# A recommendation tower on one core: the embedding products as small matmuls, one per sample, on column tiles

## The chip, the core and the metric

The kernel runs on one core of a Trainium2 chip. The metric is the time of one execution on the device in microseconds (us); of several runs the median is given. One further execution was recorded by the profiler; the rows below come from that one.

## The reference

A batch of 2048 samples. Each sample has a dense vector of 128 numbers and 26 ids, each of which selects a row of 128 numbers from its own table. With `e` the 26 rows of a sample, cut to what matters:

```python
sd = einsum('bfd,bd->bf', e, dense)          # each row times the dense vector
ss = einsum('bfd,bgd->bfg', e, e)            # all rows times all rows
pairs = ss[:, iu, ju]                        # the 325 with f < g
h = concatenate([dense, sd, pairs, dense], axis=1)
h = maximum(h @ W_top1 + b_top1, 0)          # 607 -> 512
h = maximum(h @ W_top2 + b_top2, 0)          # 512 -> 256
y = h @ W_top3                               # 256 -> 1
```

All numbers are float32.

## The kernel before

The batch is worked through in eight halves `k` of 256 samples, each in two tiles `t` of 128. Every engine has its own program, written out in order, and waits on semaphores.

GpSimd issues the gathers (line 359): for each tile one indirect DMA for each of the 18 larger tables, 128 rows at a time, into `emb[:, t]`. The index for the gathers of the next half is put in place by VectorE once the tile has been read. The eight tables of 1000 rows are kept on the core instead: VectorE makes one-hot vectors (line 804), some of them ahead of time between its other work, and TensorE looks the rows up by matmul (`hot`, line 389), in a high and a low part.

TensorE turns the gathered rows (`turn`, line 408, in five groups of four or two tables), and ScalarE or VectorE copies them from PSUM into `embT`, which holds for each sample, along the free dimension, 32 columns of 128 numbers: the dense vector, the 26 rows, and five columns of zeros. The products of a tile are made by `gram(k, t)`: eight banks of PSUM columns in turn over four banks (`DOTS_PS`, two of them called hot_ps, two dots_ps), four matmuls into each. A matmul takes four samples at once (`SPG`): 122 columns of `embT` stand still, 4 x 26 move, and of the 16 blocks that come out the four on the diagonal are wanted. Block `s` lies on partitions 32s to 32s + 31. For each bank VectorE copies the blocks 0 and 1 into `dots` and ScalarE the blocks 2 and 3 (`dots_out`, through the helpers at lines 779 and 646); a bank is written again only when both have finished with its last use (lines 423 and 424).

`dots` goes to memory and back by DMAs of SyncE to bring the pairs onto partitions (`feats`), is split into a high and a low part (`pair_hi` on ScalarE, `pair_lo` on VectorE), and feeds layer 1 of the next half on TensorE (`layer1`, line 471), then layers 2 and 3 (lines 471 and 524) one half later still. The order of TensorE in a half is: look-ups, turns of tile 0 with layer 2, gram of tile 0, layer 3, turns of tile 1 with layer 1, gram of tile 1. In the last half layer 1 stands ahead of the turns of tile 1, and these are mixed with layer 2. Behind the last gram come transposes (line 449) and the three layers of the last half, without a trip to memory.

Of the kernel before, what the change touches and what calls it, by code (L numbers as in the profile page):

```python
# [24 lines left out]
BATCH, TABLES, D = 2048, 26, 128  # L25
HALF, TILE, SPG = 256, 128, 4
JT = TILE // SPG
# [3 lines left out]
COLS = TABLES  # L31
ROWS = 32
PACKED = (SPG - 1) * ROWS + TABLES
# [80 lines left out]
def build(nc, ids_tiles, ids_hot, dense_t, tables, w1_dense, w1_pairs, b1, w2, b2, w3, spill, y):  # L114
# [4 lines left out]
    with ctx:  # L119
        def sb(name, shape, dt=fp32):  # L120
            return ctx.enter_context(nc.sbuf_tensor(name, shape, dt))
# [7 lines left out]
        dense = sb("dense", [D, HALF])  # L129
        dense_hi, dense_lo = sb("dense_hi", [D, HALF], f32r), sb("dense_lo", [D, HALF], f32r)  # L130
        emb = sb("emb", [128, 2, NG * D])
        embT = sb("embT", [D, 2, JT, SPG, ROWS])
        onehot = sb("onehot", [128, UNITS, HOT_CH, HALF], f32r)
        hot_hi = sb("hot_hi", [HOT_K, NH, HOT_CH * D], f32r)
        hot_lo = sb("hot_lo", [HOT_K, NH, HOT_CH * D], f32r)
# [65 lines left out]
        DOTS_PS = hot_ps + dots_ps  # L201
# [3 lines left out]
        def rows(slot, first, count):  # L205

            return embT[:, slot, :, :, first:first + count]
# [163 lines left out]
        def _(pe):  # L371
# [40 lines left out]
            def gram(k, t):  # L412

                done = turned_before(GR * (t + 1))
                if t == 1:
                    pe.wait_ge(turned_v, TURNS.count("v") * k + done[0])
                pe.wait_ge(turned_a, TURNS.count("a") * k + done[1])
                pe.wait_ge(dense_in, k + 1)
                pe.wait_ge(hot_in, HB * (k + 1) + 2)
                for b in range(GB):  # L420
                    u = t * GB + b
                    if u >= 4 or k:
                        pe.wait_ge(dots_v, 2 * GB * k + u - 3)
                        pe.wait_ge(dots_a, 2 * GB * k + u - 3)
                    for m in range(4):
                        group = embT[:, t, 4 * b + m, :, :]
                        out = DOTS_PS[b % 4][0:PACKED, m * 128:(m + 1) * 128].rearrange("p (s c) -> p s c", s=SPG)
                        mm = nc.tensor.matmul(out[:, :, 0:COLS], group.rearrange("d s r -> d (s r)")[:, 1:PACKED + 1],  # L428
                                              group[:, :, 0:COLS], start=True, stop=True)
                    mm.then_inc(dots_full, 1)  # L430

            def misc_bank(q, i):
# [344 lines left out]
        def _(dve):  # L777
# [105 lines left out]
            def half(k):  # L883
# [33 lines left out]
                if last:  # L917
                    result(q)

            nc.vector.memset(rows(0, SLOTS, ROWS - SLOTS), 0.0).then_inc(hot_in, 1)  # L920
            nc.vector.memset(rows(1, SLOTS, ROWS - SLOTS), 0.0).then_inc(hot_in, 1)
            nc.vector.memset(ids_sb[:, 2 * NHALF:, :], 0)
# [99 lines left out]
```

## Time and profile before

| | |
|---|---|
| median of 3 runs | 403.58 us (403.39 to 403.71) |
| profiled execution, its own time | 402.44 us |
| its span, first to last instruction | 400.5 us |
| mean granted TensorE clock | 0.981 of full speed |
| TensorE matmuls busy | 360.1 us (90%), 3001 records |
| TensorE weight loads busy | 350.2 us (87%), 3001 records |
| VectorE busy | 283.0 us (71%) |
| GpSimd busy | 278.1 us (69%) |
| ScalarE busy | 183.0 us (46%) |

A record of TensorE is one pass: a float32 matmul of the program has two, each with its weight load. Matmuls are pipelined, so the busy time of one can overlap that of the next; the distance from start to start says more than the duration. Semaphore instructions are not counted as busy.

### The profile page before, as it was taken

Reading aid. Unit: us, or ns where it says so; the run is one execution under the profiler, and the core shown is the slowest. Engines: PE = TensorE matmul, PEld = TensorE weight load, DVE = VectorE, ACT = ScalarE, POOL = GpSimd, SP = SyncE. Lnnn points to the kernel's source line nnn. Section 1 sums busy time; section 2 is a strip of 40 time slices with the busy share of each in tenths; the row PEclk is TensorE's granted clock in tenths of the full one; section 3 lists DMA queues with packets and bytes.
Section 4 is the critical chain, followed back from the end, with each engine's and each line's share of the span. In section 5 each row is a group of like instructions: output and inputs, shape, how many; then the busy total and the mean of one; then the engine's idle time right before and its main releaser. Section 6 shows DMA issues by size and latency. Waiting matters only on the chain.

```text
span 400.5 us, 8371 instructions
## 1 busy us (share of the span) xinstructions
PE 360.1 (90%) x3001; PEld 350.2 (87%) x3001; DVE 283.0 (71%) x909; ACT 183.0 (46%) x494; POOL 278.1 (69%) x295
## 2 busy tenths in 40 slices
PE   0766849989999999999999999999999999999897
PEld 0755839969998999899998999899998999899797
DVE  5997487979588757958588757959497857914343
ACT  2345524145542736245532736155523745164542
POOL 6777777777777777777777777777777777775000
PEclk9999687999999999999999999999999999999999
DMA  7995511642354133431353134331354135331000
GB/s 193 264 242 180 182 54 53 177 120 87 93 140 142 58 89 106 121 123 52 106 145 133 55 93 120 101 123 55 105 139 137 56 94 134 89 122 47 13 2 1
DMA packets 39654, 43.53 MB, mean 109 GB/s; under 512 B 26709, under 2 KB 31086, under 8 KB 39615
## 3 DMA queue, kind: packets, MB, share of 16 engines
q1 hardware_dynamic: 30399, 24.12, 21.0%
q0 software_dynamic: 9216, 18.89, 16.8%
q8 instruction: 24, 0.39, 0.4%
q14 instruction: 15, 0.12, 0.1%
HBM read 38.13 MB, written 4.85 MB: 107 GB/s over the span
## 4 chain that ended last, share of the span: by engine, by line
PE 59%; DVE 31%; ACT 4%; DMA 3%; issue 2%; SPq 1%; DVEq 0%
DVE onehot L804 26%; PE misc_ps L471 15%; PE hot_ps L428 14%; PE dots_ps L428 14%; PE turn_ps L408 7%; PE hot_ps L389 4%; DMA h<-tbl 3%; DVE h_lo L783 2%; PE misc_ps L524 2%; ACT h_hi L646 1%; DVE hot_lo L783 1%; ACT embT L646 1%; DMA pairs_all<-w_pairs 1%; ACT dots L646 1%; PE hot_ps L471 1%
## 5 line engine op out<-in xcount | busy, mean ns | idle before, releaser
L359 POOL DMA_INDIRECT emb<-tbl,index x288 | 277.3, 963 | 89.3 <-issue 86.6
L804 DVE TENSOR_SCALAR onehot<-ids_cast,row_id 125x256 fp32r<-125x256 int32 x512 | 161.7, 383 | 16.9 <-PE hot_ps L389 12.5
L389 PE MATMUL hot_ps<-onehot,hot_hi 125*128 125x256 f32 x512 | 129.2, 292 | 23.3 <-DVE hot_lo L783 16.9
L389 PE MATMUL hot_ps<-onehot,hot_lo 125*128 125x256 f32 x512 | 125.4, 284 | 0.0
L389 PEld LDWEIGHTS hot_ps<-onehot,hot_hi 125*128 125x128 f32 x512 | 98.7, 193 | 29.1 <-issue 18.8
L389 PEld LDWEIGHTS hot_ps<-onehot,hot_lo 125*128 125x128 f32 x512 | 98.9, 193 | 0.0
L646 ACT ACTIVATE embT<-hot_ps 128x256 f32<-128x256 f32 x64 | 28.1, 520 | 89.5 <-PE hot_ps L389 89.5
L428 PE MATMUL hot_ps<-embT 128*122 128x104 f32 x512 | 63.2, 278 | 4.3 <-ACT embT L646 3.6
L428 PEld LDWEIGHTS hot_ps<-embT 128*122 128x122 f32 x512 | 60.5, 196 | 5.2 <-issue 3.6
L779 DVE COPY dots<-hot_ps 32x104 f32<-32x104 f32 x128 | 32.8, 256 | 43.1 <-PE hot_ps L428 41.5
L428 PE MATMUL dots_ps<-embT 128*122 128x104 f32 x512 | 61.2, 273 | 0.0
L428 PEld LDWEIGHTS dots_ps<-embT 128*122 128x122 f32 x512 | 58.8, 191 | 0.0
L646 ACT ACTIVATE embT<-turn_ps 128x512 f32<-128x512 f32 (+1 forms) x64 | 39.4, 652 | 28.4 <-PE turn_ps L408 28.2
L408 PE MATMUL turn_ps<-ident,emb 128*128 128x128 f32 x288 | 40.8, 277 | 8.3 <-DVE embT L779 4.9
L646 ACT ACTIVATE dots<-hot_ps 32x104 f32<-32x104 f32 (+1 forms) x128 | 31.8, 249 | 33.1 <-PE hot_ps L428 31.7
L408 PEld LDWEIGHTS turn_ps<-ident,emb 128*128 128x128 f32 x288 | 32.9, 144 | 10.8 <-issue 10.7
L779 DVE COPY dots<-dots_ps 32x104 f32<-32x104 f32 x128 | 32.8, 256 | 12.6 <-PE dots_ps L428 11.0
L646 ACT ACTIVATE dots<-dots_ps 32x104 f32<-32x104 f32 (+1 forms) x128 | 31.8, 249 | 14.6 <-PE dots_ps L428 13.1
L471 PE MATMUL misc_ps<-pairs_lo,w1p_hi 128*128 128x256 f32 (+1 forms) x84 | 23.7, 282 | 0.0
L471 PE MATMUL misc_ps<-pairs_hi,w1p_hi 128*128 128x256 f32 (+1 forms) x84 | 23.7, 282 | 0.0
L471 PE MATMUL misc_ps<-pairs_hi,w1p_lo 128*128 128x256 f32 (+1 forms) x84 | 23.5, 280 | 0.0
L783 DVE TENSOR_TENSOR h_lo<-h,h_hi 128x256 fp32r<-128x256 f32 x32 | 12.3, 420 | 11.1 <-ACT h_hi L646 11.0
(111 smaller groups left out, 328.2 us busy)
## 6 DMA issues: line engine op xcount, KB each, us to landing
ids_cast<-ids_hot SPq DMA_DIRECT2D x9, 640.0 KB, 4.4
spill<-dots SPq DMA_DIRECT2D x28, 169.0 KB
emb<-tbl,index POOLq DMA_INDIRECT x288, 2.5
ids_cast<-ids_hot SPq DMA_DIRECT2D x8, 384.0 KB, 3.7
dots<-tbl SPq DMA_DIRECT2D x3, 448.0 KB
pairs_all<-tbl SPq DMA_DIRECT2D x3, 448.0 KB
dense<-dense_t SPq DMA_DIRECT2D x9, 128.0 KB
h<-tbl SPq DMA_DIRECT2D x2, 448.0 KB
```

Of the source, the lines that this page charges most:

```text
L359: pool.indirect_dma_start(emb[:, t, n * D:(n + 1) * D], None, tables[table], bass.IndirectOffsetOnAxis(index[:, t, table:table + 1], 0)).t ...
L389: mm = nc.tensor.matmul(out, part[:, c * D:(c + 1) * D], onehot[0:HOT_K, unit, c, :], start=(c == 0 and part is high), stop=(c == HOT_CH - ...
L408: mm = nc.tensor.transpose(turn_ps[u % 2][:, m * 128:(m + 1) * 128], emb[:, t, n * D:(n + 1) * D], ident[:, :])
L428: mm = nc.tensor.matmul(out[:, :, 0:COLS], group.rearrange("d s r -> d (s r)")[:, 1:PACKED + 1], group[:, :, 0:COLS], start=True, stop=True)
L471: mm = nc.tensor.matmul(out, w, x, start=start and n == 0, stop=stop and n == len(terms) - 1)
L524: mm = nc.tensor.matmul(ps[:, a:a + 1], h2[:, c, a * 128:(a + 1) * 128], w3s[:, c:c + 1], start=(c == 0), stop=(c == M2 - 1))
L646: return nc.scalar.activation(out, in_, ACT.Copy)
L779: return nc.vector.tensor_copy(out, in_)
L783: return nc.vector.tensor_tensor(out, full, high, ALU.subtract)
L804: out = nc.vector.tensor_scalar(onehot[0:HOT_K, n % UNITS, c, :], ids, row_id[0:HOT_K, c:c + 1], None, ALU.is_equal)
```

## The change

Each sample's products become a matmul of their own: 32 columns of `embT` stand still (the 26 rows, the five columns of zeros and the first column of the next sample), 26 move, and the result goes to the 32 partitions of block `s`, where the copies find it as before; a tile position selects one of four column tiles of TensorE. As the last sample's 32 columns reach one column past the end, the tensor gets one column more, which a memset clears. `embT` is now a view of it. The copies, their shapes and all waits stay.

```diff
-        embT = sb("embT", [D, 2, JT, SPG, ROWS])
+        embT_all = sb("embT_all", [D, 2 * JT * SPG * ROWS + 1])
+        embT = embT_all[:, 0:2 * JT * SPG * ROWS].rearrange("d (t j s r) -> d t j s r", t=2, j=JT, s=SPG)
...
                     for m in range(4):
-                        group = embT[:, t, 4 * b + m, :, :]
-                        out = DOTS_PS[b % 4][0:PACKED, m * 128:(m + 1) * 128].rearrange("p (s c) -> p s c", s=SPG)
-                        mm = nc.tensor.matmul(out[:, :, 0:COLS], group.rearrange("d s r -> d (s r)")[:, 1:PACKED + 1],
-                                              group[:, :, 0:COLS], start=True, stop=True)
+                        for s in range(SPG):
+                            one, at = ((t * JT + 4 * b + m) * SPG + s) * ROWS, m * 128 + s * 32
+                            mm = nc.tensor.matmul(DOTS_PS[b % 4][32 * s:32 * s + 32, at:at + COLS],
+                                                  embT_all[:, one + 1:one + 1 + ROWS], embT_all[:, one:one + COLS],
+                                                  start=True, stop=True, tile_position=(0, 32 * s))
                     mm.then_inc(dots_full, 1)
...
+            nc.vector.memset(embT_all[:, 2 * JT * SPG * ROWS:], 0.0)
             nc.vector.memset(rows(0, SLOTS, ROWS - SLOTS), 0.0).then_inc(hot_in, 1)
```

## Rows read from the trace of the kernel before

**Rows 1.** The page: TensorE's granted clock in 40 slices, in tenths (9: 90% or more).
```profile
PEclk9999687999999999999999999999999999999999
```

**Rows 2.** The page: the chain that ended last, shares of the span by line.
```profile
DVE onehot L804 26%; PE misc_ps L471 15%; PE hot_ps L428 14%; PE dots_ps L428 14%; PE turn_ps L408 7%; PE hot_ps L389 4%; DMA h<-tbl 3%; DVE h_lo L783 2%; PE misc_ps L524 2%; ACT h_hi L646 1%; DVE hot_lo L783 1%; ACT embT L646 1%; DMA pairs_all<-w_pairs 1%; ACT dots L646 1%; PE hot_ps L471 1%
```

**Rows 3.** The chain in order of time, pieces of gram: start us, us, what.
```profile
41.78 3.60 PE hot_ps L428 x16
...
238.48 1.69 PE hot_ps L428 x16
...
283.05 1.69 PE hot_ps L428 x16
```

**Rows 4.** Groups by line, GpSimd: busy us, mean ns | idle before and its releasers.
```profile
L359 POOL DMA_INDIRECT emb<-tbl,index x288 | 277.3, 963 | 89.3 <-issue 86.6 <-DMA index<-ids_tiles 1.8 <-DVE index L779 0.9
```

**Rows 5.** Timeline of GpSimd, last gather of two tiles: start us, us, instruction [idle].
```profile
322.04 0.94 POOL L359 DMA_INDIRECT emb<-tbl,index  x1 [0.30 <-issue]
...
367.21 0.94 POOL L359 DMA_INDIRECT emb<-tbl,index  x1 [0.30 <-issue]
```

**Rows 6.** Timeline of TensorE in halves 6 and 7, columns as in rows 5.
```profile
324.47 0.44 PE L408 MATMUL turn_ps<-ident,emb 128*128 128x128 f32 x2
...
327.60 1.85 PE L428 MATMUL hot_ps<-embT 128*122 128x104 f32 x16
...
356.73 1.85 PE L428 MATMUL hot_ps<-embT 128*122 128x104 f32 x16
...
363.54 0.97 PE L524 MATMUL misc_ps<-w3s,h 128*128 128x1 f32 x8
...
376.18 0.38 PE L408 MATMUL turn_ps<-ident,emb 128*128 128x128 f32 x2
376.31 0.37 PE L471 MATMUL misc_ps<-h_hi,w_hi 128*128 128x256 f32 x1
...
377.08 1.92 PE L428 MATMUL hot_ps<-embT 128*122 128x104 f32 x16 [0.17 <-issue]
...
385.38 0.82 PE L449 MATMUL misc_ps<-ident,dots 122*128 122x122 f32 x6 [0.45 <-DVE ys L779]
```

**Rows 7.** Groups by line and shape, columns as in rows 4.
```profile
L428 PE MATMUL hot_ps<-embT 128*122 128x104 f32 x512 | 63.2, 278 | 4.3 <-ACT embT L646 3.6 <-DVE embT L779 0.5 <-issue 0.2
L428 PEld LDWEIGHTS hot_ps<-embT 128*122 128x122 f32 x512 | 60.5, 196 | 5.2 <-issue 3.6 <-DVE embT L779 0.9 <-ACT embT L646 0.7
...
L779 DVE COPY dots<-hot_ps 32x104 f32<-32x104 f32 x128 | 32.8, 256 | 43.1 <-PE hot_ps L428 41.5
...
L465 PEld LDWEIGHTS misc_ps<-ident,pairs_all 128*64 128x64 f32 x4 | 0.4, 112 | 0.0
```

**Rows 8.** Timeline of ScalarE, gram of half 6, tile 1.
```profile
328.63 0.51 ACT L646 ACTIVATE dots<-hot_ps 32x104 f32<-32x104 f32 x2 [2.90 <-PE hot_ps L428]
...
334.61 0.51 ACT L646 ACTIVATE dots<-dots_ps 32x104 f32<-32x104 f32 x2 [0.34 <-PE dots_ps L428]
```

**Rows 9.** Timeline of ScalarE and VectorE, gram of half 7, tile 0.
```profile
357.86 0.51 ACT L646 ACTIVATE dots<-hot_ps 32x104 f32<-32x104 f32 x2
...
359.15 0.63 ACT L646 ACTIVATE pairs_hi<-pairs_all 128x512 fp32r<-128x512 f32 x1
359.81 1.04 ACT L646 ACTIVATE dots<-dots_ps 32x104 f32<-32x104 f32 x4
...
361.87 0.42 DVE L783 TENSOR_TENSOR pairs_lo<-pairs_all,pairs_hi 105x256 fp32r<-105x256 f32 x1
```

**Rows 10.** Timeline of ScalarE, gram of half 7, tile 1.
```profile
378.72 0.84 ACT L697 ACTIVATE h<-misc_ps,b2s 128x256 f32<-128x256 f32 x2
```

**Rows 11.** DMA queues (packets, MB, share); issues (KB each, median us to landing).
```profile
q8 instruction: 24, 0.39, 0.4%
...
emb<-tbl,index POOLq DMA_INDIRECT x288, 2.5
```

**Rows 12.** Waits of the first 12 us: us in total, times, longest.
```profile
DVE onehot L804 <- DMA ids_cast<-ids_hot: 3.3, 1, 3.3
```

## The prediction

> **What bounds the kernel now.** I read the page first, for the shares and the granted clock: TensorE is busy 90% of 400.5 us (the table), and from the eighth of the 40 slices on its clock is granted in full [rows 1]. Then the chain of waits: 14% of the span is the matmul of line 428 into hot_ps, 14% the same into dots_ps, 26% the one-hot compares of line 804 [rows 2]. So all sixteen calls of gram lie on the chain, 16 x 6.83 = 109 us. The pieces in order of time show why 6.83: four pieces of 16 matmul records in 1.69 to 1.72 us. A record is a pass, there are two for each fp32 matmul, so a pass takes 107 ns, one of the eight banks (four matmuls) 0.855 us, a call 6.83 us; the same piece comes back 44.57 us later, which is the period of a half [rows 3].
>
> A chain names the last link only, so I looked for a second bound with no slack. It is GpSimd: 288 gathers at 0.963 us, each with 0.3 us of issue behind it, and of its 89.3 us of idle time all but 2.7 are that issue [rows 4]. It waits for nobody. Its half of 36 gathers takes 36 x 1.25 = 45 us, about what the half of TensorE takes (44.57), and TensorE, which began far behind, has caught up: the last gather of half 6, tile 1 is issued at 322.04 and lands some 2.5 us later [rows 11], and the transposes that read it start at 324.47 [rows 4 to 6]. From there a faster TensorE has to wait for the gathers. The last gather of all is issued at 367.21 whatever TensorE does [rows 5]. So time saved in gram before half 6 is lost, and time lost in gram is paid in full.
>
> **What the change does, part by part.**
>
> *The matmul.* A group of four samples was two passes: a load of 122 columns, 104 moving columns. It becomes eight passes, each a load of 32 columns and 26 moving ones, on column tile s. A bank goes from 8 passes to 32. To break even a pass must cost 855 / 32 = 26.7 ns.
>
> What sets a pass today? Line 524 loads 128 columns and moves one column: eight records in 0.97 us, of which 0.25 is the last one's own time, so 0.72 / 7 = 103 ns, almost the 107 ns of gram with 104 moving columns [rows 6]. The moving side is not what costs; the load is. Loads get shorter with fewer columns: 193 ns mean for 122 columns here, 112 ns for the 64 of line 465 [rows 7].
>
> The price of the new pass is not in the trace. From below: if the loads of different tiles overlap, the two passes of one sample still share a tile, and a group costs between two passes (all four tiles at once) and four samples one behind the other with their second pass hidden. From above: no overlap at all, so 107 x 32 / 122 = 28 ns when the load shrinks with its columns, or, by the line through 64 and 122 columns (1.4 ns a column, 67 ns for 32, so 67 / 193 of 107), 37 ns. I estimate 16 ns: each sample pays one serial pass, about 32 ns (the middle of 28 and 37), and hides the other, since today each load already runs under the matmul before it. A bank is then 32 x 16 = 0.51 us; with all four tiles at once about 0.26 us.
>
> A rule speaks for the overlap: the Trainium skill (TensorEngine Tiling (Array Packing), Key Properties) says that different tiles can execute their weight loads and matmuls in parallel; no row here shows it. By that rule alone a bank would be nearer 0.26 us, and the sum below hardly other, as the copies set the pace; against it stands rival A.
>
> *The copies out of PSUM.* They are unchanged, and below 0.53 us a bank they are what is late next. ScalarE takes two copies per bank, 0.51 us and 0.53 from start to start; in gram of half 6, tile 1 it starts its first at 328.63, 1.03 us after gram's start, and ends at 335.12, with three idle times of 0.32, 0.34 and 0.34, 1.00 us, in it [rows 8]. VectorE's two are as long (256 ns each) [rows 7].
>
> *Half 6, tile 1.* Its start, 327.60, is held by the gather (last transposes at 324.47, then the 24 matmuls of layer 1). First bank 0.855 - 0.51 = 0.35 us sooner, ScalarE's 1.00 us of idle gone: 1.35 us, passed on to half 7 through h1, the one-hots and the look-ups.
>
> *Half 7, tile 0.* Bank 7 can be written once bank 3 is drained. ScalarE's first copies stay behind layer 2's output, 1.13 us after gram's start (357.86 against 356.73); then 0.53 + 0.53 + 0.66 (pairs_hi) + 1.06 = 2.78, so bank 3 is free at 3.91 and TensorE done at about 4.45 instead of 6.81. Line 524 adds 0.83: 5.3. Layer 1 needs the second pairs_lo; it ends at 5.56 today (361.87 + 0.42 - 356.73) and with VectorE's waits gone near 5.15: the first pairs_lo follows pairs_hi at 2.85, then 0.72 for it, 1.1 for two banks, 0.43 for the second [rows 9]. So layer 1 starts at 5.3 instead of 6.81 + 0.83 = 7.64 [rows 6]: 2.3 us. Total 3.65; the last transposes, at 376.18 [rows 6], would come at 372.5, still behind the last landing (367.21 + 2.5 = 369.7).
>
> *Half 7, tile 1.* From gram's start (377.08) to the transposes of line 449 (385.38) are 8.30 us. ScalarE: first copies at 0.76, then 8 x 0.53 and 0.87 for layer 2's output: 5.87, and 0.15 for the hand-over: 6.0 [rows 10]. 2.3 us.
>
> Together 1.35 + 2.3 + 2.3 = 5.95 us.
>
> *Change of tiling, twice a call.* Nothing in the trace shows a switch to 32-column tiles and back. From below nothing; from above each switch waits for the matmul in flight, 0.27 us [rows 7]. Over the three calls that count, 0 to 1.6 us; I take 0.6, as only the switch at the start delays the copies.
>
> *Instructions.* TensorE's records grow from 3001 pairs by 512 x 6 = 3072. The instruction queue's 24 packets hold 0.39 MB and take 0.4% of 16 engines' span, 25.6 us or 1.07 us each [rows 11]. A call grows from 64 pairs of records to 256, 512 instructions, about two such packets in 5 us: hidden if they are fetched ahead. If not, 24 more packets cost up to 26 us.
>
> *The memset of one column* runs on VectorE ahead of its first compare, which waits 3.3 us for ids_cast [rows 12]; without that cover it is under the 0.42 us that VectorE takes for 256 columns [rows 9]. The tensor's extra column moves no data.
>
> **Sum.** 5.95 - 0.6 = 5.35 us. The profiled execution took 402.44 us (span 400.5), so 397.1; the median of the runs is 403.58, 1.1 above it, so I forecast 398.3 us.
>
> **Rivals.**
>
> *A. Loads of different tiles do not overlap* (slower). Price 28 to 37 ns a pass, a bank 0.90 to 1.18 us; at 32 ns 1.02 us, a call 8.2, 1.36 us more, sixteen times on the chain: +22 us, 425 (at 28 ns +5, 409). It decides from 26.7 ns. For it: the loads bound the pass today, and nothing in the trace shows two loads at once. Against it: here each load has its own quarter of the columns.
>
> *B. The starts have a floor.* The nearest two starts of matmuls here are at 376.18 (two transposes, the second about 0.11 later) and 376.31, some 20 to 30 ns apart [rows 6]. At 26 ns a bank is 0.83 us, a call 6.66: 3 x 0.17 = 0.5 us gained, 0.6 lost to the switches: 403.5. A rule bears on it: the Trainium skill (TensorEngine Tiling (Array Packing), Instruction Overhead) warns that each matmul carries about 60 cycles, so that nothing is gained by splitting a dimension that is already small; by an estimate from that figure at 2.4 GHz a bank would be 32 x 25 ns = 0.80 us and the whole about 402.5.
>
> *C. The clock falls.* While it was granted at half (1.2 GHz), two banks took 3.60 us where they take 1.69 at 2.4 GHz [rows 3]; the engine had stood idle ahead of that, and the fifth slice shows the drop [rows 1]. A TensorE that waits for copies and gathers may lose the clock again. A new bank at half speed is 1.02 us, so each call that it catches costs 1.36 us, as in A, and what runs behind it is slowed too: with half of the calls caught +11 us, 413; it decides when four calls' worth on the chain, 5.4 us, is lost. Against it: the clock held in every slice from the eighth on, waits for one-hots included.
>
> **Chances.** The forecast 0.60 (own range 396.5 to 400.5: below, no cost for the switches and banks at 0.26 us; above, switches at 1.6 us and copies half as much freed). A 0.20; code that arrives late 0.02. B 0.13. C 0.05. What can be told from no change is 0.2%, 0.8 us. B falls half into faster, the rest into same and slower: faster 0.66, same 0.07, slower 0.27. To leave out no more than 2 in 10, the range has to reach into A: 396.5 to 420.
>
> **What would show it.** Right: starts of line 428 in a sample's pair some 30 ns apart and those of the next sample under 10; a bank in 0.5 us or less; ScalarE's copies in gram back to back (0.53); GpSimd's last gather still at 367; idle of TensorE before the transposes of line 408 in halves 3 to 6. Wrong: records of line 428 evenly 27 ns or more apart (A, B), the granted clock at half in or behind gram (C), or idle before line 428 that nothing releases (code).

## The result, and the profile after

The changed kernel takes 409.87 us (407.81 to 417.65, 4 runs) where the kernel before took 403.64 beside it: a ratio of 1.0137, 95% interval 1.0095 to 1.018. The forecast was 398.3 us and faster; the change made it slower. The page of the changed kernel, its lines as in [rows 1, 2, 7, 11] (line numbers are 1 or 2 higher; gram is line 429 now):

```profile
span 415.5 us, 14516 instructions
...
PE 337.6 (81%) x6073; PEld 316.7 (76%) x6073; DVE 283.4 (68%) x910; ACT 183.4 (44%) x494; POOL 278.8 (67%) x295
...
PEclk9999668999999889988899899978899699987869
...
q8 instruction: 48, 0.79, 0.8%
...
PE 45%; DVE 32%; issue 9%; ACT 6%; DMA 4%; POOL 2%; SPq 1%; DVEq 0%; POOLq 0%; ACTq 0%
```

The profiled execution of these four was the slowest of them (417.65 us), so all that follows on the inside of an execution is read from a second recording of the same kernel, of 408.55 us. Its granted clock and its last gram (timeline of TensorE: start us, us, instruction [idle before]), which answers to the row at 377.08 in [rows 6]:

```profile
PEclk9999868998999899988899889987899799999959
```

```profile
331.46 0.77 PE L429 MATMUL hot_ps<-embT_all 128*32 128x26 f32 x64
...
377.95 0.74 PE L429 MATMUL hot_ps<-embT_all 128*32 128x26 f32 x64 [0.17 <-issue]
378.55 0.75 PE L429 MATMUL dots_ps<-embT_all 128*32 128x26 f32 x64
379.14 0.18 PE L429 MATMUL hot_ps<-embT_all 128*32 128x26 f32 x1
381.83 0.74 PE L429 MATMUL hot_ps<-embT_all 128*32 128x26 f32 x63 [2.50 <-issue]
382.42 0.74 PE L429 MATMUL dots_ps<-embT_all 128*32 128x26 f32 x63
385.87 0.20 PE L429 MATMUL dots_ps<-embT_all 128*32 128x26 f32 x1 [2.71 <-issue]
...
388.32 1.86 PE L451 MATMUL misc_ps<-ident,dots 122*128 122x122 f32 x8 [0.45 <-DVE ys L781]
```

Read the first column against the count. 64 passes start within 0.60 us, 9.3 ns apart: two banks in 0.60 us where they took 1.69 to 1.72 [rows 3]. The matmul became almost three times as fast. But then, in the middle of a bank, between two passes that wait for nothing in the program, TensorE stands still for 2.50 us, and 126 records later for 2.71 us. "issue" means that nothing which the profile shows released it. Such an idle time is called a late block further on; the experiments show why. The waits of TensorE, summed over the execution (us in total, times, longest):

```profile
PE hot_ps L429 <- issue: 13.4, 11, 3.3
PE dots_ps L429 <- issue: 10.5, 8, 2.7
```

That is 23.9 us; the kernel before had 0.2 [rows 7]. The second loss stands behind gram: the mean granted clock of this execution is 0.918, and among the stretches at half, 1.2 GHz, are two behind such idle times (windows: stretch, us, busy time of PE, PEld, DVE, ACT and POOL, then the granted clock, DMA share, GB/s):

```profile
319.40:326.20 6.80, 6.80 (x45) 6.75 (x45) 3.28 (x11) 1.22 (x3) 5.28 (x6) 0.50 0.22 60
384.20:394.40 10.20, 8.08 (x38) 7.89 (x38) 1.52 (x11) 1.68 (x12) 0.00 (x0) 0.50 0.01 2
```

Where the time went, by four starts in each execution (gram of half 6, tile 1; the last gram; the transposes of line 449 behind it; the end of the span). Three kernels of the experiments stand beside, for later:

| stretch, us | before | changed | pairs of samples | one tile in a row | 128 instructions later |
|---|---|---|---|---|---|
| to gram of half 6, tile 1 | 327.60 | 331.46 | 328.20 | 328.08 | 327.29 |
| from there to the last gram | 49.48 | 46.49 | 46.45 | 51.18 | 49.41 |
| last gram to the transposes | 8.30 | 10.37 | 5.94 | 9.21 | 6.68 |
| transposes to the end | 15.12 | 18.08 | 15.21 | 16.83 | 16.72 |
| span | 400.5 | 406.4 | 395.8 | 405.3 | 400.1 |

The changed kernel gains 2.99 us in the second stretch, and loses 3.86 ahead of it, 2.07 in the last gram and 2.96 behind it, where the transposes and layer 1 run at half clock.

### The profile page after: what moved, and what is told of

Its sections match the earlier page's. It is cut to its first block, busy times and chain, and to the rows that moved or that the text cites. A ratio compares the mean times of both kernels' runs of the same rounds, so it can differ in the third digit from the quotient of the medians.

```text
span 415.5 us, 14516 instructions
## 1 busy us (share of the span) xinstructions
PE 337.6 (81%) x6073; PEld 316.7 (76%) x6073; DVE 283.4 (68%) x910; ACT 183.4 (44%) x494; POOL 278.8 (67%) x295
## 4 chain that ended last, share of the span: by engine, by line
PE 45%; DVE 32%; issue 9%; ACT 6%; DMA 4%; POOL 2%; SPq 1%; DVEq 0%; POOLq 0%; ACTq 0%
DVE onehot L806 25%; PE misc_ps L473 16%; PE turn_ps L409 8%; PE hot_ps L390 8%; PE hot_ps L429 4%; PE dots_ps L429 4%; ACT dots L648 3%; DMA h<-tbl 3%; DVE dots L781 2%; PE misc_ps L526 2%; POOL emb L360 2%; DVE h_lo L785 2%; DVE hot_lo L785 1%; ACT h L686 1%; DMA pairs_all<-w_pairs 1%
## 5 line engine op out<-in xcount | busy, mean ns | idle before, releaser
L390 PE MATMUL hot_ps<-onehot,hot_hi 125*128 125x256 f32 x512 | 135.8, 302 | 25.4 <-DVE hot_lo L785 17.8
L648 ACT ACTIVATE embT_all<-hot_ps 128x256 f32<-128x256 f32 x64 | 28.2, 521 | 96.0 <-PE hot_ps L390 92.1
L409 PE MATMUL turn_ps<-ident,emb 128*128 128x128 f32 x288 | 49.5, 317 | 10.9 <-DVE embT_all L781 4.9
L648 ACT ACTIVATE embT_all<-turn_ps 128x512 f32<-128x512 f32 (+1 forms) x64 | 39.4, 652 | 41.9 <-PE turn_ps L409 41.9
L409 PEld LDWEIGHTS turn_ps<-ident,emb 128*128 128x128 f32 x288 | 39.9, 166 | 14.3 <-issue 11.3
L429 PE MATMUL hot_ps<-embT_all 128*32 128x26 f32 x2048 | 31.4, 198 | 21.6 <-issue 14.2
L429 PE MATMUL dots_ps<-embT_all 128*32 128x26 f32 x2048 | 36.0, 200 | 14.4 <-issue 11.7
L429 PEld LDWEIGHTS hot_ps<-embT_all 128*32 128x32 f32 x2048 | 25.8, 113 | 26.9 <-issue 21.9
L429 PEld LDWEIGHTS dots_ps<-embT_all 128*32 128x32 f32 x2048 | 28.9, 115 | 16.8 <-issue 12.5
L781 DVE COPY embT_all<-turn_ps 128x512 f32<-128x512 f32 x16 | 11.5, 720 | 19.6 <-PE turn_ps L409 19.6
```

Of the source, the lines that this page charges most:

```text
L390: mm = nc.tensor.matmul(out, part[:, c * D:(c + 1) * D], onehot[0:HOT_K, unit, c, :], start=(c == 0 and part is high), stop=(c == HOT_CH - ...
L409: mm = nc.tensor.transpose(turn_ps[u % 2][:, m * 128:(m + 1) * 128], emb[:, t, n * D:(n + 1) * D], ident[:, :])
L429: mm = nc.tensor.matmul(DOTS_PS[b % 4][32 * s:32 * s + 32, at:at + COLS], embT_all[:, one + 1:one + 1 + ROWS], embT_all[:, one:one + COLS] ...
L648: return nc.scalar.activation(out, in_, ACT.Copy)
L781: return nc.vector.tensor_copy(out, in_)
```

## The experiments

Two theories stood after the result. **Code:** TensorE's instructions reach it in blocks of 256, and gram now uses them up faster than they come. **Clock:** an emptier gram lets the clock fall, and what stands behind gram pays. Rivals to both: the idle times belong to 32-column tiles, or to buffers and copies.

**Pairs of samples on two tiles of 64 columns.** Half the instructions of the changed kernel, 256 in a call.

```diff
-                        for s in range(SPG):
...
+                        for p in range(2):
+                            one = ((t * JT + 4 * b + m) * SPG + 2 * p) * ROWS
+                            out = DOTS_PS[b % 4][64 * p:64 * p + 64, m * 128 + 64 * p:m * 128 + 64 * p + 64]
+                            mm = nc.tensor.matmul(out.rearrange("p (s c) -> p s c", s=2)[:, :, 0:COLS],
+                                                  embT_all[:, one + 1:one + 1 + 2 * ROWS],
+                                                  embT[:, t, 4 * b + m, 2 * p:2 * p + 2, 0:COLS],
+                                                  start=True, stop=True, tile_position=(0, 64 * p))
```

> Two samples share a matmul on one of two 64-column tiles: 256 TensorE instructions a call of gram, as before the change, instead of 512. Theory 1, code arrives late (the stalls inside banks, 0.8 to 2.6 us, stand every 256 instructions, and the granted clock falls because of them): no gap over 0.3 us inside a bank, a call 5 to 5.6 us as the copies allow, clock at full speed from about 70 us on, 397 to 400 us. Theory 2, the clock falls because TensorE has too little to do in gram, with or without stalls: no stalls either, but half speed behind the calls of gram as with the change, mean clock 0.90 to 0.93, 403 to 409 us.

Measured: 398.9 us (397.92 to 399.81), ratio 0.99 (0.988 to 0.9919). It beats both kernels. Its page and its timeline:

```profile
PEclk9999678999999989998999989999999999999999
...
q8 instruction: 32, 0.52, 0.5%
```

```profile
322.64 0.33 PE L409 MATMUL turn_ps<-ident,emb 128*128 128x128 f32 x1 [2.51 <-DMA emb<-tbl,index]
...
374.65 1.14 PE L430 MATMUL hot_ps<-embT_all 128*64 128x52 f32 x32 [0.17 <-issue]
375.60 1.13 PE L430 MATMUL dots_ps<-embT_all 128*64 128x52 f32 x32
376.53 0.67 PE L430 MATMUL hot_ps<-embT_all 128*64 128x52 f32 x16
377.41 0.68 PE L430 MATMUL hot_ps<-embT_all 128*64 128x52 f32 x16 [0.22 <-ACT dots L650]
377.94 1.21 PE L430 MATMUL dots_ps<-embT_all 128*64 128x52 f32 x32
...
380.59 0.61 PE L453 MATMUL misc_ps<-ident,dots 122*128 122x122 f32 x4 [0.45 <-ACT dots L650]
```

32 passes in 0.95 us, 29.7 ns apart, 0.475 us a bank; the waits left inside the call are those for the copies, none there is "issue" (the 0.17 us at its start stands in the kernel before too [rows 6]), and the clock holds in the last halves. TensorE now waits 2.51 us for a gather ahead of the transposes, as the forecast said of a faster TensorE.

**Two groups of a bank in the old way, two in the new.**

```diff
+                        if m < 2:
+                            group = embT[:, t, 4 * b + m, :, :]
+                            out = DOTS_PS[b % 4][0:PACKED, m * 128:(m + 1) * 128].rearrange("p (s c) -> p s c", s=SPG)
+                            mm = nc.tensor.matmul(out[:, :, 0:COLS], group.rearrange("d s r -> d (s r)")[:, 1:PACKED + 1],
+                                                  group[:, :, 0:COLS], start=True, stop=True)
+                        else:
+                            for s in range(SPG):
...
```

> In each bank two groups are done as before the change (four samples a matmul) and two as after it (one sample a matmul): 320 instructions a call instead of 512 or 256, a bank 0.43 + 0.14 = 0.57 us, close to the copies' 0.53. Theory 1, late code: a stall inside a bank in at most every second call and under 1 us, clock held, 397 to 401 us. Theory 2, too little to do: TensorE is busy through gram, clock held, 397 to 400 us. A third theory, that each change of tiling drains TensorE (0.27 us, here twice a bank): a bank takes about 1.1 us, a call 8.8 us, 425 us or more.

Measured: 409.07 us (406.53 to 409.27), ratio 1.0123 (1.0087 to 1.0159).

```profile
363.15 0.57 PE L430 MATMUL hot_ps<-embT_all 128*122 128x104 f32 x4
363.65 0.33 PE L435 MATMUL hot_ps<-embT_all 128*32 128x26 f32 x16
363.91 0.67 PE L430 MATMUL hot_ps<-embT_all 128*122 128x104 f32 x4
364.51 0.33 PE L435 MATMUL hot_ps<-embT_all 128*32 128x26 f32 x16
```

From 363.65 to 364.51, a bank is 0.86 us, for 4 passes at 107 ns and 16 at 9.3 ns, 0.58 us: 0.28 us for two changes of tiling, 0.14 us each. A rule bears on it: the Trainium skill (TensorEngine Tiling (Array Packing), Key Properties) says that a change of the tiling mode drains TensorE; the trace agrees, with 0.14 us. The run has no idle times inside gram, but its clock was at half for 34 us from 43 us on; this call takes 6.77 us to the next matmul behind it (363.15 to 369.92), near the 6.83 of before. What was lost early stays lost: its third gram starts at 95.27 us, 4.98 later than in the kernel before, its last at 383.59, 6.51 later. Its time lies outside what either theory expected; it prices the switch, and says little of the two theories.

**The loops exchanged: four matmuls in a row on the same tile.** As many instructions as in the changed kernel, in another order.

```diff
-                    for m in range(4):
-                        for s in range(SPG):
+                    for s in range(SPG):
+                        for m in range(4):
```

> The changed kernel with the two inner loops exchanged: four matmuls in a row go to the same column tile, all else the same, 512 instructions a call. If the 8 ns from pass to pass come from the overlap of different tiles: 28 to 37 ns a pass, a bank 0.9 to 1.2 us, a call 7.2 to 9.5 us. By theory 1 the code then keeps up (256 instructions take 3.6 us or more), no gaps inside banks and the clock holds: 408 to 425 us. If the passes are short for another reason, all stays as with the change: 408 to 412 us, with its gaps and falls of the clock.

Measured: 405.95 us (405.15 to 407.38), ratio 1.006 (1.004 to 1.008).

```profile
382.85 1.38 PE L429 MATMUL hot_ps<-embT_all 128*32 128x26 f32 x60 [0.88 <-issue]
384.04 0.21 PE L429 MATMUL dots_ps<-embT_all 128*32 128x26 f32 x1
...
386.85 0.18 PE L429 MATMUL dots_ps<-embT_all 128*32 128x26 f32 x1 [1.33 <-issue]
```

60 passes in 1.19 us: on one tile they follow each other after 19.8 ns, twice as far apart as across tiles. That is less than the 28 to 37 ns expected, so the idle times did not go away. They are shorter, 0.88 and 1.33 us, but they end 4.00 us apart (382.85, 386.85), as those of the changed kernel end 4.04 us apart (381.83, 385.87). So the distance does not follow the pace of the passes. Between 60 and 390 us the mean clock is 0.99, as before; still the run is slower than before.

**The changed kernel with embT in bfloat16** (the products are those of rounded values): one pass for a matmul, half the instructions, tiles as in the change.

```diff
-        embT_all = sb("embT_all", [D, 2 * JT * SPG * ROWS + 1])
+        embT_all = sb("embT_all", [D, 2 * JT * SPG * ROWS + 1], mybir.dt.bfloat16)
```

> The changed kernel with the embeddings' products taken from bfloat16 instead of float32 values: one pass for each matmul instead of two, on the same four column tiles, 256 instructions a call. Theory 1, late code: no gaps over 0.3 us inside a bank, a call about 5 us, and the clock held; 397 to 400 us. Theory 2, too little to do: TensorE has still less to do than with the change, so the clock falls behind gram as often or more; 403 to 410 us.

Measured: 404.49 us (402.31 to 405.79, 8 runs), ratio 1.0037 (1.0013 to 1.0062).

```profile
PEclk9999555996889878996989888996899796998969
...
q8 instruction: 32, 0.52, 0.5%
```

```profile
L429 PE MATMUL hot_ps<-embT_all 128*32 128x26 bf16 x1024 | 16.1, 179 | 26.7 <-ACT dots L648 13.5 <-ACT embT_all L648 7.6 <-DVE dots L781 3.3
```

No idle time by "issue" is left between the passes of a bank (1.2 us in three places is all that gram has, the longest 0.51 us and at the start of a call), with 32-column tiles, the same buffers and the same copies: these alone do not cause it. TensorE waits for the copies instead, and the clock falls behind nearly every call (mean 0.868).

**The kernel before with embT in bfloat16** (rounded in the same way): an emptier gram with no column tiles at all.

```diff
-        embT = sb("embT", [D, 2, JT, SPG, ROWS])
+        embT = sb("embT", [D, 2, JT, SPG, ROWS], mybir.dt.bfloat16)
```

> The kernel before the change with the embeddings' products taken from bfloat16 values: four samples a matmul on the whole array as before, but one pass instead of two, 128 instructions a call. It asks whether the clock falls because of column tiles or because gram leaves TensorE little to do. Too little to do: banks of 0.2 to 0.43 us, the copies set a call of about 5 us, TensorE is half empty in it, and the clock falls behind gram as in e4_one_pass (mean clock 0.86 to 0.95; 401 to 406 us). Column tiles as the reason: the clock holds from 70 us on, and the time is that of e1_pairs, 397 to 400 us.

Measured: 401.99 us (399.86 to 402.86, 10 runs), ratio 0.9944 (0.992 to 0.9969), mean clock 0.893.

```profile
PEclk9989655996899898998899899998899798998969
```

The clock falls here too, with neither late code nor tiles; that is the clock theory by itself: a gram with less to do is enough. As neither kernel with bfloat16 holds the clock of before, their times also show how little a fast gram is worth when it falls.

**The changed kernel with a matmul of 208 columns at the head of each bank** (its result is written over).

```diff
+                    base = (t * JT + 4 * b) * SPG * ROWS
+                    nc.tensor.matmul(DOTS_PS[b % 4][0:32, 0:208], embT_all[:, base:base + ROWS],
+                                     embT_all[:, base:base + 208], start=True, stop=True, tile_position=(0, 0))
                     for m in range(4):
```

> The changed kernel with one matmul more at the head of each bank, on the first column tile: 32 columns stand still, 208 move, and what it writes is written over by the real ones. It adds 4 instructions to the 64 of a bank and about 0.2 us of streaming to its 0.27. Theory 1 (code arrives every 4 us or so for 256 instructions, whatever the tiles do): the stalls stay, somewhat shorter (0.5 to 2 us), the distance from one stalled block to the next stays 3.9 to 4.2 us. Theory 2 (TensorE has too little to do): the clock falls less, mean 0.94 to 0.98 instead of 0.92. If both hold the time lies between the change and before, 403 to 408 us; if the stalls alone make the clock fall, it falls as with the change and the time is 408 to 412 us.

Measured: 405.78 us (404.73 to 407.63, 10 runs), ratio 1.0071 (1.0045 to 1.0097), mean clock 0.971. More work, and 4 us less than the changed kernel: the clock holds, while 18.3 us of "issue" in gram are left of 23.9 (15.9 ahead of the small matmuls, 2.4 ahead of the added ones).

**The changed kernel with one matmul of the old kind at the head of each bank** (written over as well).

```diff
+                    for m in range(1):
+                        group = embT[:, t, 4 * b + m, :, :]
...
+                        mm = nc.tensor.matmul(out[:, :, 0:COLS], group.rearrange("d s r -> d (s r)")[:, 1:PACKED + 1],
+                                              group[:, :, 0:COLS], start=True, stop=True)
                     for m in range(4):
```

> The changed kernel with the first four samples of each bank also done in the way of before, one matmul of 122 columns on the whole array ahead of the small ones, which write over it. It adds 0.21 us of work and two changes of tiling to a bank. From e2_hybrid, whose banks took 0.857 us for 0.43 + 0.14 of work, a change of tiling costs about 0.14 us: a bank 0.27 + 0.21 + 0.28 = 0.76 us, a call 6.1 us or more, stalls under 1 us (four banks take 3.0 us of the 4 that 256 instructions need). Clock: held if load is what counts, mean 0.95 or more, 404 to 409 us; if the change of tiling itself keeps the clock down, as in the first 77 us of e2_hybrid, half speed in places and 409 us or more.

Measured: 409.22 us (407.84 to 411.79), ratio 1.0151 (1.0082 to 1.022). The clock is at full from 74 to 391 us, but it was at half for 27 of the 31 us before, and each bank now takes 0.77 us with its switches. Inconclusive on its own.

**The changed kernel once more**, unchanged.

> The changed kernel once more, unaltered, for an undisturbed profile beside the other runs of this call. Both theories: stalls inside banks of gram at every 256th TensorE instruction, half speed behind most calls; 407 to 411 us, mean clock about 0.92.

Measured: 410.03 us (407.01 to 413.2), ratio 1.0131 (1.0058 to 1.0205). Its recording is the one shown above.

**Pairs of samples with no-operations between the matmuls**, to add code alone.

```diff
+                            for i in range(4):
+                                pe.nop(nofuse=True)
```

> The kernel with two samples a matmul (e1_pairs, 398.9 us, no stalls, clock 0.97), with four empty instructions (no operation) put behind each matmul of gram: the work is the same, and the instructions of a call are 512 again. If late code alone makes the stalls: gaps of 0.5 to 2 us come back at every 256th instruction, with the same loads and tiles as in e1_pairs; 401 to 406 us. If not code, but the loads on 32-column tiles make them: no gaps, 398 to 400 us. A miss for both if an empty instruction takes 50 ns on the queue: banks 1.6 us long, evenly, and 425 us or more.

Measured: 397.39 us (396.75 to 398.46), ratio 0.9832 (0.9804 to 0.986). Both pages count 10420 instructions: the no-operations never reached the program, so it tells nothing of code and only repeats the first experiment.

**Pairs of samples with waits that are long met ahead of each matmul**, four or eight: two or four semaphore instructions.

```diff
+                            for w in range(8):
+                                pe.wait_ge(hot_in, 1 + w % 2)
```

> The kernel with pairs of samples, and eight waits ahead of each of its matmuls that have long been met; they become four semaphore instructions, so a call of gram has 512 instructions for TensorE, as many as in the changed kernel, with the same matmuls as in the kernel with pairs. If instructions arrive in blocks of 256 some 4 us apart whatever they are: a call of at least about 8 us, a time of 405 us or more (16 calls each 3 us longer, part of it hidden behind the gathers), and idle times that nothing releases at one instruction in 256. If late instructions have nothing to do with it and only a tiling with 32 columns stalls: no idle time of over 0.5 us inside a call, and, with semaphore instructions of 10 ns or less, 398 to 400 us. If each semaphore instruction costs 30 ns or more of issue, every matmul comes about 120 ns after the one before it, evenly, and the run tells nothing.

> The same with four waits ahead of each matmul, two semaphore instructions: 384 instructions for TensorE in a call. At 256 in some 4 us a call needs 6 us, about what the call of the kernel before takes: if late instructions are the cause, idle times at one instruction in 256 of up to 1.5 us, calls of 6 us, and a time between that of the kernel with pairs (398) and that of the run with eight waits, about 399 to 402 us. If they are not, 398 us and calls of 4.3 to 5 us.

Measured: 781.43 us (779.0 to 782.32), ratio 1.9354 (1.927 to 1.9438), and 562.54 us (560.25 to 564.91), ratio 1.3967 (1.3903 to 1.4031). Against the pairs alone the 4096 semaphore instructions cost 382 us, 93 ns each, and the 2048 cost 164 us, 80 ns each (at mean granted clocks of 0.685 and 0.774). TensorE never came near the pace of 256 instructions in 4 us, so as a test of code both miss. The pages help by a count. The instruction queue moved 20 packets for 7347 instructions (kernel before in bfloat16), 24 for 8371 (before), 32 for 10420, 36 for 11444, 40 for 12468 (four waits), 48 for 14516 (changed): 256 instructions a packet in each step, whatever they are; 0.79 MB / 48 is 16 KB each.

**The changed kernel with 64 instructions put ahead of its program.**

```diff
             pe.wait_ge(s_ident, 2)
+            for w in range(128):
+                pe.wait_ge(s_ident, 1 + w % 2)
             first_half()
```

> The changed kernel with 128 waits that are met already put ahead of TensorE's first matmul; they become 64 semaphore instructions, which at 80 to 95 ns each are over in 5 to 6 us, while TensorE waits for its first one-hots until 10 us. Nothing in gram is changed, but every instruction of TensorE behind them stands 64 places later in its program. If instructions arrive in blocks of 256, each of the idle times that nothing releases moves 64 instructions earlier in its call, which is one bank of 32 passes: in the last call from the passes 1 of bank 4 and 31 of bank 7 to 1 of bank 3 and 31 of bank 6, in half 5, tile 1 from pass 8 of bank 5 to pass 8 of bank 4, and where only the second half of a call had one, a second may come into bank 7; the time stays at 405 to 415 us. If the idle times belong to the buffers, the copies or the tiles, they stay at the passes where they were.

Measured: 404.46 us (401.06 to 410.28, 8 runs), ratio 1.0019 (0.9979 to 1.0058). Gram is untouched, and its idle times move. Two things were not as expected: the time lies below the 405 to 415 us, and the last call has no row with "issue" inside it any more, where two at moved places were expected.

**The same with one-column matmuls, 256, 64 and 128 instructions** (64, 16 and 32 matmuls of two passes, each a load and a matmul).

```diff
             pe.wait_ge(s_ident, 2)
+            for w in range(64):
+                c = 32 * (w % 4)
+                nc.tensor.matmul(misc_ps[0][c:c + 32, 0:1], ident[:, c:c + 32], ident[:, 0:1],
+                                 start=True, stop=True, tile_position=(0, c))
             first_half()
```

> The changed kernel with 64 float32 matmuls of one column (256 instructions) ahead of TensorE's first matmul, into a bank that is written over later, while TensorE waits for its first one-hots. If the edges of the blocks of 256 instructions set the time, they come back to where they were in the changed kernel: idle times at pass 1 of bank 4 and pass 31 of bank 7 in the last call, and a time of 407 to 413 us. If it was the work at the start that made the kernel with 64 more instructions faster, this one is as fast or faster: 401 to 405 us.

> The same with 16 matmuls of one column, 64 instructions and no semaphore instruction. If the place of the edges sets the time: the idle times as with the 64 semaphore instructions (the last call has none; pass 8 of bank 4 in half 5, tile 1) and 402 to 406 us. If the semaphore instructions had to do with it, 407 to 413 us, as the changed kernel.

> The same with 32 matmuls of one column, 128 instructions. The edges of the blocks lie two banks earlier than in the changed kernel, in the last call at pass 1 of bank 2 and pass 31 of bank 5. If the place of the edges sets the time it lies between the other two, 402 to 411 us; an idle time at these passes, or none, shows whether the one ahead of it is late as well.

Measured: 256 instructions, 411.96 us (409.08 to 413.1), ratio 1.0179 (1.0125 to 1.0234); 64 instructions, 406.92 us (404.22 to 412.53, 10 runs), ratio 1.0072 (1.0039 to 1.0106); 128 instructions, 402.45 us (400.03 to 406.08, 10 runs), ratio 0.9978 (0.9944 to 1.0012). Rows with "issue" in gram of halves 5 and 6, tile 0, the last of each call that has one of over 0.7 us, first of the changed kernel, then with 64 semaphore instructions ahead, with 128 and with 256 instructions:

```profile
272.38 0.32 PE L429 MATMUL dots_ps<-embT_all 128*32 128x26 f32 x6 [1.68 <-issue]
...
319.34 0.41 PE L429 MATMUL dots_ps<-embT_all 128*32 128x26 f32 x14 [1.64 <-issue]
```

```profile
314.20 0.72 PE L429 MATMUL dots_ps<-embT_all 128*32 128x26 f32 x45 [0.78 <-issue]
```

```profile
271.80 0.25 PE L429 MATMUL hot_ps<-embT_all 128*32 128x26 f32 x5 [2.07 <-issue]
...
315.52 0.31 PE L429 MATMUL hot_ps<-embT_all 128*32 128x26 f32 x12 [1.76 <-issue]
```

```profile
276.26 0.32 PE L429 MATMUL dots_ps<-embT_all 128*32 128x26 f32 x6 [1.98 <-issue]
...
323.58 0.43 PE L429 MATMUL dots_ps<-embT_all 128*32 128x26 f32 x13 [1.52 <-issue]
```

The count is what is left of a bank behind the idle time. In the changed kernel 6 and 14 passes of the call's last bank (the dots_ps of banks 6 and 7) are left; with 64 instructions, 32 passes, ahead 45 passes are left in half 6, a bank of 32 and 13 more; with 128 it is 5 and 12, but in hot_ps, which is bank 5, two banks earlier; with 256 again 6 and 13 in the last bank (records are missing here and there, so counts can be a little short). The edges move with the place in the program, and 256 brings them back, and the time with them. The pages count 63, 127 and 255 instructions more than the changed kernel where 64, 128 and 256 were put in, so the edges of these three lie one instruction later than the names say.

The 64 instructions by matmuls give 406.92 us, a little above the 402 to 406 expected, and 5 us below the run with 256: not the semaphore instructions made the difference, but the place. The place is not all, though: the ten executions go from 404.22 to 412.53 us, and the one that was recorded, the longest, has two idle times in its last call where none was expected:

```profile
385.78 0.41 PE L429 MATMUL dots_ps<-embT_all 128*32 128x26 f32 x27 [2.22 <-issue]
...
389.66 0.65 PE L429 MATMUL dots_ps<-embT_all 128*32 128x26 f32 x32 [2.54 <-issue]
```

They stand a bank earlier than in the changed kernel, so the edges are where the count puts them; whether a block is late there differs from execution to execution.

In the last call of the changed kernel the edges at pass 1 of bank 4 and pass 31 of bank 7 cost 2.50 and 2.71 us. With 256 instructions ahead the first comes back (2.22 us at bank 4), and the second stands just behind the last pass, ahead of layer 3 (line 526):

```profile
391.54 1.84 PE L526 MATMUL misc_ps<-w3s,h 128*128 128x1 f32 x8 [1.78 <-issue]
```

With 128 instructions ahead the timeline of that call is

```profile
376.70 0.74 PE L429 MATMUL hot_ps<-embT_all 128*32 128x26 f32 x64 [0.17 <-issue]
377.30 0.75 PE L429 MATMUL dots_ps<-embT_all 128*32 128x26 f32 x64
377.90 0.46 PE L429 MATMUL hot_ps<-embT_all 128*32 128x26 f32 x32
379.28 0.45 PE L429 MATMUL hot_ps<-embT_all 128*32 128x26 f32 x32 [0.92 <-ACT dots L652]
381.20 0.74 PE L429 MATMUL dots_ps<-embT_all 128*32 128x26 f32 x64 [1.48 <-ACT dots L652]
```

No row has "issue" inside the call, but the 1.48 us are not the copies' either. Bank 6 waits for the copies of bank 2, the first half of ScalarE's row at 379.15 (below), which are done near 379.7; and the weight load of the bank's first pass (PEld) did start at 379.78, while the next followed after 1.32 us of "issue":

```profile
379.15 1.04 ACT L652 ACTIVATE dots<-dots_ps 32x104 f32<-32x104 f32 x4
```

```profile
379.78 0.11 PEld L429 LDWEIGHTS dots_ps<-embT_all 128*32 128x32 f32 x1 [0.16 <-issue]
381.21 0.63 PEld L429 LDWEIGHTS dots_ps<-embT_all 128*32 128x32 f32 x63 [1.32 <-issue]
```

So the edge expected at pass 31 of bank 5 is late here too, a few instructions on. It costs little, because the copies are behind as well: ScalarE waits 0.46 us for it. The other edge, at bank 2, shows no idle time. A last view is that of the DMA queues from 378 to 388 us in the changed kernel, in 40 slices of 0.25 us:

```profile
DMA  0000002000000000000030000000000000000000
...
q8 instruction: 2, 0.03, 1.4%
```

Two packets, both of the instruction queue (the view does not say for which engine): at about 379.6, 2.2 us before TensorE goes on at 381.83, and at 383.0, 1.2 us after it has gone on and 2.8 before it goes on again at 385.87. If they are TensorE's, as the match with its edges and the count of packets suggest, the second was not there ahead of time: it came only once TensorE had begun the block before it. Two rules of the Trainium skill bear on it. Runtime: NRT & Kernel Launch (Instruction fetch mechanics) says that instructions come in 16 KiB blocks of 256, the next fetched while the present one runs, and that crossing an edge is mostly hidden; Advanced Engine Details and Errata (ISA Cache) gives the cache two lines of that size, and 128KB, eight such blocks, on TensorE. The packets agree with the size of a block, and a fetch that begins only when a block is entered is what two lines, not eight, would give. On "mostly hidden" the measurement decides: it holds for the pairs, whose 256 instructions in the last call last 4.43 us (374.65 to 379.08), not here, where 126 passes last 1.2 us.

## Why the prediction was wrong, step by step

**Right, as far as the runs show.** GpSimd has no slack: its last gather starts at 366.77 in the changed kernel where it was 367.21 [rows 5], and with pairs TensorE waits for gathers. The weight loads of tiles overlap. The copies set the pace, but in another kernel than the one forecast: with pairs the stretch from the last gram to the transposes is 5.94 us, forecast 6.0; the last halves and this stretch together gain 3.03 + 2.36 = 5.39 us, where the sum had 5.95, though half 6, tile 1 starts 0.60 us later than before. The change of tiling, bounded at 0.27 us, is 0.14 us; three at the starts of calls are 0.42 us, where the sum had 0.6. That the pairs take 398.9 us, near the 398.3 of the forecast, fits its sum on the copies, but they have half the instructions and a bank of 0.475 us.

**Mis-sized.** The bank was taken as 0.51 us; it is 0.30, 9.3 ns a pass and not 16. The line through two loads gave 67 ns for a load of 32 columns; the profile lists 114 ns, and still the passes follow each other after 9.3 ns, or 19.8 on one tile: the listed length of a load was no measure of the pace. Rival A's price was too high as well: on one tile a pass takes 19.8 ns and not 28 to 37, so it would not have been slower by itself. B's floor of 20 to 30 ns is not there (its own terms, 0.5 us gained and 0.6 lost, give 403.7 us rather than 403.5, and 0.80 us a bank gives 402.9 rather than 402.5). All three erred on the slow side, and it was the unexpected speed that called up what follows.

**The step that failed** is the one on instructions: "about two such packets in 5 us: hidden if they are fetched ahead", with a chance of 0.02. The count was right (48 packets), but the blocks are not there in time: 23.9 us of idle by "issue", 5.21 of them in the last gram. What the forecast left undone is the demand as a rate: 256 instructions are 128 passes, 13.7 us at 107 ns, 2.0 us at its own 16 ns, and 1.2 us at 9.3 ns. Its 2.5 us from a gather's issue to its landing [rows 11] would have been a near row for the time that one fetch takes. Its upper price, 1.07 us for each of 24 more packets, 26 us, happens to lie near the 23.9 us of idle; that is luck: a late block costs 2.5 to 2.7 us in the last gram, and the other 18.7 us of idle, ahead of it, cost far less on balance (gram of half 6, tile 1 starts 3.86 us later than before), as gram itself is shorter there, and a TensorE without late blocks waits for gathers (12.7 us in all with pairs).

**Rival C came true as well,** at a chance of 0.05, and for the reason it gives: TensorE waits more, so the clock falls. What spoke against it, that the clock held through waits from the eighth slice on, was a trace in which TensorE sat idle 4.3 us ahead of gram's passes in the whole execution [rows 7]. Its price was put on gram (1.36 us a call), but what paid was the work behind gram: 10.2 us at half speed after the last call.

How the two share the loss: with neither (pairs, half the instructions and slower passes) 398.9 us; with late code and a clock of 0.99 in the long middle (one tile in a row) 405.95; with the fallen clock and no late code (bfloat16) 404.49; with both, about 410. Against pairs the one-tile order loses 9.5 us of span, and the table shows where: 4.73 from half 6 to the last gram, 3.27 in the last gram and 1.62 behind it. The runs with shifted edges change nothing but the place of late code in gram, and go from 402.45 to 411.96. The recorded executions of 128 and 256 instructions differ most ahead of gram of half 6, tile 1 (327.29 and 335.33 us).

Where the changed kernel loses its 10.6 us of span against pairs, the table tells too: 3.26 ahead of half 6, tile 1, 4.43 in the last gram, and 2.87 behind it. The 4.43 us stand where two late blocks cost 5.21. The other two stand where TensorE ran at half: it was busy 6.80 us in the first of the two stretches and 8.08 in the second, so by an estimate half of that, 3.4 and 4.0 us, is the price of the clock. (The second is more than the 2.87, as this stretch begins inside the last gram.) Two more numbers limit what the clock explains. With 128 instructions ahead its mean is 0.919, as in the changed kernel (0.918), and the time is 402.45 us: those 7 us lie in where the late blocks and the half clock fall. And late blocks alone do not bring the clock down: the one-tile order has 13.1 us of "issue" in gram and the run with 208 columns more 18.3, both with a mean clock of 0.971.

## What to carry to other kernels

Price an edit's instructions as a rate at the new speed, not as a volume: 256 of TensorE's instructions, weight loads counted, should last some 4 us wherever a stall counts, which is 31 ns a pass on average. That is the distance at which late blocks came in these runs (3.4 to 4.2 us where two follow each other); a block that lasted 4.43 us (pairs) came in time, blocks of 128 passes in 1.2 us (the change) and 2.5 us (one tile in a row) did not. Where small matmuls run faster than that, larger ones on fewer tiles can win although each is slower: 29.7 ns passes of two samples beat 9.3 ns passes of one by 11 us. And when the busiest engine is made to wait, look behind the wait too, for what then runs at half clock.

## What the runs showed that was not expected

- Passes on different column tiles start 9.3 ns apart, on the same 32-column tile 19.8 ns, on two 64-column tiles 29.7 ns.
- A semaphore instruction that waits for nothing costs TensorE 80 to 93 ns between matmuls, in runs whose mean granted clock was 0.774 and 0.685.
- The same kernel takes 402 to 412 us by the number of instructions ahead of it, a spread of 2.4%, and with 64 instructions ahead from 404 to 412.5 us in ten executions: where blocks of 256 end in a short fast loop is worth more than many edits. A kernel that is compared with another one that has a few more instructions should be tried with both placements.
- A late block can carry another name: at the border of two banks the profile put 1.48 us down to ScalarE's copies, and only the row of weight loads showed that the copies had been done. It can also stand behind the loop, ahead of the next matmul of another line.
